# The norm of the first expert pass folded for two groups at a time, and the zero rows written earlier

## The chip, the cores and the metric

The kernel runs on one core of a Trainium2 chip. The metric is the time of one execution on the device, in microseconds (us). The core's engines run side by side: TensorE (PE, with its weight loads shown as PEld), VectorE (DVE), ScalarE (ACT), GpSimd (POOL) and SyncE (SP, which here only issues DMAs). They wait for one another by semaphores. Each engine takes its instructions strictly in the order in which they are written, so an instruction that waits holds up all that stand behind it on that engine.

## The reference

The input `x` has 64 sequences of 128 rows of 128 numbers. Two layers, each a gated attention to a context and a gated feed-forward part, are added to it in turn:

```
x = x + tanh(g_xattn[0]) * L0_xattn(layernorm(x), ctx)
x = x + tanh(g_ffn[0])   * L0_ffn(layernorm(x))
x = x + tanh(g_xattn[1]) * L1_xattn(layernorm(x), ctx)
x = x + tanh(g_ffn[1])   * L1_ffn(layernorm(x))
```

The change touches the second line, a mixture of experts over the 64 x 128 = 8192 rows:

```
logits = xf @ gate_w.T
topw, topi = top_k(softmax(logits), 2)       # two of 8 experts for each row
topw = topw / topw.sum(-1)
eo  = (silu(xf @ wg[e]) * (xf @ wu[e])) @ wd[e]
y   = sum over a row's two experts of topw * eo
shared = silu(xf @ swg) * (xf @ swu) @ swd
return y + shared
```

## The kernel before

The program is one long sequence of phases: A is the first attention, B the experts, C and D the second layer. All phases keep `X`, the 8192 rows, in on-chip memory as 64 blocks of 128 rows, and work in **groups** of four blocks (512 rows): 16 groups, numbered 0 to 15.

Phase B has two passes. The **first pass** goes once over the 16 groups. For each group it normalizes the rows, transposes them, computes the router's logits and the two picks of each row, ranks the rows of each expert (a running count `run` is carried from group to group), runs the shared expert, and computes the keys and values of the second layer's attention. It also copies each normalized row twice into `routed_rows`, a buffer in device memory that is sorted by expert: GpSimd does that with indirect DMAs, one for each block and pick, so eight for each group ("scatters" below). The **second pass** takes 40 tiles of 512 rows out of that buffer, one expert for each tile, and writes the results to `routed_out`; phase C gathers them. An expert's last tile reads past its rows, so behind the end of every expert's rows, and in one spare tile, zero rows have to be written before the second pass loads its first tile.

Nothing but the order of the written code sets the order of the work. Each engine has a function `group(k)`, called for k = 0 to 18; within it the pieces of neighbouring groups are woven together: in step k the group k is started (its moments, its norm), group k-1 is transposed and routed, group k-2 goes through the shared expert, and group k-3 is scattered. The steps in question:

- **moments(k)** on VectorE (L296 to L306): statistics of the four blocks, then minus the mean (`lnB_negmean`) and the variance plus epsilon (`lnB_vareps`). It comes early in step k, after `lower(k-3, 2)` and `weights(k-2)` and ahead of `places(k-2)` (the rows' places in the sorted buffer, `b_slots`) and `x_lower(k-1)` (L1470, `b_xl`).
- **fold(k-1)** on GpSimd (`lean_pool`, L313 and L315): the power -1/2 of `lnB_vareps` gives `lnB_rstd`, and a product gives `lnB_shift`. It stands between the two halves of step k's eight scatters (L1418).
- **apply(k)** on ScalarE (L322) writes the normalized rows `b_xnw` with that scale and shift. It comes near the end of ScalarE's step k.
- **x_transposes(k)** on TensorE (L984) come near the end of its step k, and ScalarE's `x_upper(k)` (`b_xh`) and VectorE's `x_lower(k)` (`b_xl`) split the transposed rows at the start of step k+1.

The scale and shift have two slots, one for even and one for odd groups. After the last group VectorE's `table()` (L1569 to L1601) turns the final counts into the experts' ends (`b_end_i`, its first instruction) and into the table of tiles (`b_src_i`, its last). SyncE waits for the table, reads each expert's end into a register, issues the eight zero writes (L947) and the spare one (L949), waits for them and for all scatters to land, and only then loads the first tiles (L934).

Of the kernel before, what the change touches and what calls it, by code (L numbers as in the profile page):

```python
# [15 lines left out]
P = 128  # L16
# [25 lines left out]
def flamingo_gated(nc, x, ctx_tokens, mask, g_xattn, g_ffn, W, diagonal, gate_w, wg, wu, wd, swg, swu, swd,  # L42
# [13 lines left out]
    def sem(name):  # L56

        s = nc.alloc_semaphore(name=name)
        sems_of_phase.append(s)
        return s  # L60
# [13 lines left out]
    with top:  # L74
# [208 lines left out]
        def lean_sems(tag):  # L283
            return [sem(f"{tag}_{what}") for what in ("stats", "pair", "moments", "rstd", "shift", "normed")]

        def lean_tiles(stack, tag):
            return (sb(stack, f"{tag}_stats", [P, 2, GB, 6]), sb(stack, f"{tag}_mv", [P, 2, GB, 2]),
                    sb(stack, f"{tag}_vareps", [P, 2, GB]), sb(stack, f"{tag}_rstd", [P, 2, GB]),
                    sb(stack, f"{tag}_shift", [P, 2, GB]), sb(stack, f"{tag}_negmean", [P, 2, GB]))
# [420 lines left out]
        with ExitStack() as st:  # L710
# [55 lines left out]
            hx = sb(st, "b_hx", [P, 2, GT], F32R)  # L766
            ysb = sb(st, "b_ysb", [P, GT])
            ln = lean_tiles(st, "lnB")

            cnt = sb(st, "b_cnt", [P, E])  # L770
            cq = sb(st, "b_cq", [P, E])
# [43 lines left out]
            eup_h = sem("b_expert_upper")  # L815
            eup_l = sem("b_expert_lower")
            lnB = lean_sems("b_ln")
            kv_loaded = sem("b_key_weights_loaded")
            wkvT_done, wkvT_ready = sem("b_key_weights_T_done"), sem("b_key_weights_T_ready")
            ctx_loaded = [sem("b_ctx_loaded_even"), sem("b_ctx_loaded_odd")]  # L820
# [75 lines left out]
            with nc.Block() as block:  # L896
                @block.sync
                def _(sp):
# [21 lines left out]
                    for g in range(NG):  # L920
                        store_keys(g)
                        store_values(g)
                        if g + 2 < NG:
                            load_context(g + 2)

                    def source_of(t):
                        return sp.value_load(src_i[0:1, bass.ds(t, 1)], min_val=0, max_val=SPARE)
# [12 lines left out]
                        sp.dma_start(ys[bass.ds(t * TT, TT), :].rearrange("(p c) d -> p (c d)", c=TC),  # L940
                                     yw[:, i % 2, :, :].rearrange("p c d -> p (c d)")).then_inc(t_stored[i % 2], 16)

                    sp.wait_ge(zeros_ready, 1)
                    sp.wait_ge(table_ready, 1)
                    for e in range(E):
                        end = sp.value_load(end_i[0:1, e:e + 1], min_val=0, max_val=SPARE - TT)
                        sp.dma_start(xs[bass.ds(end, TT), :].rearrange("(p c) d -> p (c d)", c=TC), zeros[:, :])\  # L947
                          .then_inc(padded, 16)
                    sp.dma_start(xs[SPARE:SPARE + TT, :].rearrange("(p c) d -> p (c d)", c=TC), zeros[:, :])\  # L949
                      .then_inc(padded, 16)  # L950
                    sp.wait_ge(padded, 16 * (E + 1))
                    for s in range(SLOTS):
                        sp.wait_ge(scattered[s], 16 * 2 * GB * len(range(s, NG, SLOTS)))
# [432 lines left out]

                @block.gpsimd
                def _(pool):
                    pool.iota(iota_i[:, :], pattern=[[1, E]], base=0, channel_multiplier=0)
                    pool.iota(base_i[:, :], pattern=[[CAP, E]], base=0, channel_multiplier=0)  # L1390
                    pool.iota(tile_i[:, :], pattern=[[1, TILES]], base=0, channel_multiplier=0).then_inc(consts_i, 1)
# [7 lines left out]
                    pool.tensor_copy(one[:, :], ones_f[:, :])  # L1399
                    pool.wait_ge(tri_step, 2)  # L1400
                    pool.tensor_copy(tri[:, :], tri_f[:, :]).then_inc(tri_ready, 1)
                    def fold(g):
                        lean_pool(pool, g, g % 2, ln, lnB)

                    def fill():
                        pool.memset(zeros[:, :], 0.0).then_inc(zeros_ready, 1)
# [16 lines left out]
                    def group(k):  # L1423
                        if on(k - 3):
                            scatter(k - 3, 1)
                        if on(k - 1):
                            fold(k - 1)
                        if k == 2:
                            fill()
                        if on(k - 3):  # L1430
                            scatter(k - 3, 0)
# [28 lines left out]
                def _(v):  # L1460
# [105 lines left out]
                    def table():  # L1566

                        last = run[:, NG % 2, :]
                        v.tensor_copy(end_i[:, :], last)  # L1569
                        v.tensor_tensor(cnt[:, :], last, base8[:, :], ALU.subtract).then_inc(tstep, 1)  # L1570
                        v.wait_ge(tstep, 1)
                        v.tensor_scalar(cq[:, :], cnt[:, :], 1.0 / TT, (TT - 1.0) / TT - 0.5 + 0.5 / TT,
# [80 lines left out]
                    def group(k):  # L1653
                        if on(k - 3):
                            lower(k - 3, 2)
                        if on(k - 2):
                            weights(k - 2)
                        if on(k):
                            moments(k)
                        if k == 0:  # L1660
                            constants()
                        if k == 1:
                            shared_up_lower()
                        if on(k - 2):
                            places(k - 2)
                        if k == NG - 1 + 2:
                            table()
                        if on(k - 1):
                            x_lower(k - 1)
                        if k == 1:  # L1670
                            shared_down_lower()
                        if on(k - 2):
                            mul(k - 2, 0)
                        if 0 <= k - 2 < E:
                            expert_lower(k - 2)
                        if on(k - 2):
                            mul(k - 2, 1)
                            lower(k - 2, 0)
                        if on(k - 3):
                            add_y(k - 3)  # L1680
                        if on(k - 1):
                            pick(k - 1)
                        if on(k - 2):
                            mul(k - 2, 2)
                        if on(k - 1):
                            masks(k - 1)
                        if on(k - 2):
                            lower(k - 2, 1)
# [1365 lines left out]
```

## Time and profile before

| | us |
|---|---|
| median of 3 runs | 1156.54 (1153.14 to 1156.83) |
| the profiled execution's own time | 1158.96 |
| its span in the trace | 1157.3 |
| PE busy | 989.0 (85%) |
| DVE busy | 937.8 (81%) |
| ACT busy | 766.5 (66%) |
| POOL busy | 620.9 (54%) |
| the 128 scatters (L1418) on POOL | 125.0 busy, 47.5 idle ahead of them |
| the 16 powers of phase B (L313) | 20.5 |

"Busy" is the time in which an engine executes; the share is of the whole span, over phases with different limits, so the stretch that matters has to be looked at by itself. The first pass lies between about 117 us (the first statistics of phase B) and 320 us (the last scatter); the second pass begins with the load at 327.5 us.

### The profile page before, as it was taken

The numbers are of one execution on the slowest core, as the hardware profiler recorded it, in microseconds if no ns is written. First come the engines' busy times: TensorE is split into PE (matmuls) and PEld (weight loads), VectorE is DVE, ScalarE is ACT, GpSimd is POOL, SyncE is SP. The second block draws the span as 40 slices with busy tenths as digits, with TensorE's granted clock in tenths as the row PEclk, the third lists the DMA queues.
The fourth block names the chain that finished last, engine by engine and source line by source line (L and its number), as shares of the span: only waits on it lengthen the run. The fifth ranks groups of instructions, "written<-read, shape, count | busy, mean of one in ns | idle before, by whom it ended". The sixth has DMA issues, their size and how long they took to land.

```text
span 1157.3 us, 22607 instructions
## 1 busy us (share of the span) xinstructions
PE 989.0 (85%) x6235; PEld 745.0 (64%) x6273; DVE 937.8 (81%) x3093; ACT 766.5 (66%) x1638; POOL 620.9 (54%) x718
## 2 busy tenths in 40 slices
PE   4886698888749999962799999999999988999997
PEld 3665576767537888851466666666666666777775
DVE  4996699888747888866889988998989867888885
ACT  3664687766537777732477777777777756777775
POOL 2220478787724444446578888888886353323220
PEclk9998799999969999985699999999999999999998
DMA  3546432323368888832122211222121000010000
GB/s 105 134 130 143 125 92 83 91 82 92 115 188 269 271 281 279 277 107 46 27 38 39 39 35 32 39 38 38 35 35 26 1 1 10 19 29 19 20 28 28
DMA packets 129716, 100.91 MB, mean 87 GB/s; under 512 B 64600, under 2 KB 107392, under 8 KB 129616
## 3 DMA queue, kind: packets, MB, share of 16 engines
q1 hardware_dynamic: 115664, 57.31, 18.9%
q0 software_dynamic: 13952, 42.42, 12.4%
q8 instruction: 44, 0.72, 0.3%
q14 instruction: 56, 0.46, 0.1%
HBM read 43.57 MB, written 30.56 MB: 64 GB/s over the span
## 4 chain that ended last, share of the span: by engine, by line
PE 23%; DVE 13%; POOL 8%; issue 7%; ACT 3%; DMA 1%; DVEq 0%; POOLq 0%; ACTq 0%
PE c_psS L2272 3%; PE c_psS L2273 3%; PE c_psS L2274 3%; POOL c_yr L2545 3%; PE c_bA L2175 3%; POOL c_ln_rstd L313 3%; DVE c_ln_stats L296 2%; PE c_psO L2119 2%; DVE c_mx L2736 2%; PE c_psS L2093 2%; POOL c_yr L2553 1%; ACT c_n L322 1%; DVE c_sc L2744 1%; PE c_bB L2144 1%; DVE d_hm L2957 1%
## 5 line engine op out<-in xcount | busy, mean ns | idle before, releaser
L2545 POOL DMA_INDIRECT c_yr<-routed_out,homes x128 | 134.7, 1052 | 40.8 <-issue 38.4
L1418 POOL DMA_INDIRECT routed_rows<-b_xnw,b_slots x128 | 125.0, 977 | 47.5 <-issue 36.1
L322 ACT ACTIVATE c_n<-c_y,c_ln_shift,c_ln_rstd 128x128 f32<-128x128 f32 x192 | 79.1, 488 | 35.8 <-POOL c_ln_shift L315 35.7
L1445 POOL TENSOR_TENSOR b_hl<-b_hf,b_hh 128x512 fp32r<-128x512 f32 x40 | 51.6, 1290 | 87.9 <-ACT b_hh L1350 87.9
L313 POOL TENSOR_TENSOR c_ln_rstd<-c_ln_vareps,half_neg 128x4 f32<-128x4 f32 x64 | 67.6, 1056 | 46.1 <-DVE c_ln_vareps L306 45.5
L2272 PE MATMUL c_psS<-d_wkh,d_xl 128*128 128x512 f32 x192 | 88.6, 461 | 0.7
L2632 POOL TENSOR_TENSOR lnD_rstd<-lnD_vareps,half_neg 128x4 f32<-128x4 f32 x16 | 16.2, 1014 | 121.6 <-DVE lnD_vareps L306 121.6
L2491 ACT ACTIVATE c_kbd<-c_kbd,d_big,d_hsc 128x512 f32<-128x512 f32 x64 | 52.0, 813 | 38.8 <-DVE d_hsc L2963 38.8
L2273 PE MATMUL c_psS<-d_wkl,d_xh 128*128 128x512 f32 x192 | 76.4, 398 | 0.0
L2274 PE MATMUL c_psS<-d_wkh,d_xh 128*128 128x512 f32 x192 | 76.2, 397 | 0.0
L2175 PE MATMUL c_bA<-c_l2T,c_hT 128*128 128x128 f32 x512 | 62.2, 275 | 4.2 <-issue 2.4
L2175 PEld LDWEIGHTS c_bA<-c_l2T,c_hT 128*128 128x128 f32 x512 | 61.1, 192 | 0.4
L2093 PE MATMUL c_psS<-c_kbd,c_qT 64*128 64x308 f32 x256 | 53.3, 494 | 7.9 <-DVE c_sc L2744 7.1
L2353 ACT ACTIVATE c_pT<-c_psP 103x384 f32<-103x384 f32 x128 | 55.1, 485 | 6.6 <-PE c_psP L2106 6.2
L2119 PE MATMUL c_psO<-c_pT,c_vp 103*64 103x128 f32 (+1 forms) x768 | 57.5, 286 | 0.2 <-ACT c_pT L2353 0.2
L2119 PEld LDWEIGHTS c_psO<-c_pT,c_vp 103*64 103x64 f32 (+1 forms) x768 | 41.7, 139 | 24.6 <-issue 21.0
L2106 PEld LDWEIGHTS c_psP<-ident,c_pr 128*103 128x103 f32 x384 | 47.6, 173 | 15.4 <-issue 9.1
L2106 PE MATMUL c_psP<-ident,c_pr 128*103 128x128 f32 x384 | 55.2, 281 | 0.0
L2736 DVE TENSOR_REDUCE c_mx<-c_psS 128x8 f32<-128x616 f32 x64 | 50.8, 793 | 4.4 <-PE c_psS L2093 4.4
L2753 DVE TENSOR_REDUCE c_sm<-c_pr 128x8 f32<-128x616 f32 x64 | 50.3, 786 | 4.9 <-ACT c_pr L2345 3.9
L2957 DVE TENSOR_REDUCE d_hm<-c_kbd 128x1 f32<-128x512 f32 x64 | 43.7, 683 | 12.9 <-ACT c_kbd L2484 12.1
L2744 DVE TENSOR_TENSOR c_sc<-c_psS,c_mx 128x616 f32<-128x616 f32 x64 | 50.9, 795 | 1.1
(395 smaller groups left out, 3264.6 us busy)
## 6 DMA issues: line engine op xcount, KB each, us to landing
b_wc<-b_we POOLq DMA_DIRECT2D x40, 624.0 KB, 4.0
b_xnw<-routed_rows SPq DMA_DIRECT2D x40, 258.0 KB, 4.0
routed_out<-b_yw SPq DMA_DIRECT2D x40, 256.0 KB, 2.6
X<-in_x SPq DMA_DIRECT2D x16, 256.0 KB, 3.1
out_x<-X SPq DMA_DIRECT2D x16, 256.0 KB, 2.3
ctxs<-in_ctx SPq DMA_DIRECT2D x16, 154.0 KB
mski<-in_mask_BxS_if SPq DMA_DIRECT2D x16, 154.0 KB, 4.3
ctxv<-in_ctx SPq DMA_DIRECT2D x16, 154.0 KB
```

The costliest lines, as they stand in the source:

```text
L313: pool.tensor_tensor(rstd_t, vareps, half_neg[:, :], ALU.pow).then_inc(rstd, 1)
L322: i = act.activation(dst(b), src(b), ACT.Identity, bias=shift_t[:, slot, b:b + 1], scale=rstd_t[:, slot, b:b + 1])
L1418: pool.indirect_dma_start(out=xs, out_offset=bass.IndirectOffsetOnAxis(ap=slots[:, c, g * GB + b:g * GB + b + 1], axis=0), in_=xnw[:, g % ...
L2093: i = pe.matmul(psS[:, k, 0:HB], qT[half, slot, b * P:(b + 1) * P], kbd[half, slot, b, k * HB:(k + 1) * HB], start=True, stop=True)
L2106: i = pe.transpose(psP[0:CH, k, c * P:(c + 1) * P], pr[:, b % 2, at_key:at_key + CH], ident[:, :])
L2119: i = pe.matmul(psO[k * DB:(k + 1) * DB, b * P:(b + 1) * P], vp[0:chunk[c], slot, b, k, c, :], pT[0:chunk[c], b % 2, k, c, :], start=(c == ...
L2175: i = pe.matmul(at(bA, b), hT[:, f, b * P:(b + 1) * P], l2T[:, f, :], start=False, stop=(b == GB - 1 and f == FT - 1))
L2272: pe.matmul(psH[b % 2][:, :], lo, wkh[:, k, :], start=False, stop=False)
L2273: pe.matmul(psH[b % 2][:, :], h, wkl[:, k, :], start=False, stop=False)
L2274: i = pe.matmul(psH[b % 2][:, :], h, wkh[:, k, :], start=False, stop=(k == TAPS - 1))
L2545: pool.indirect_dma_start(out=yr[:, g % 2, c, b, :], out_offset=None, in_=ys, in_offset=bass.IndirectOffsetOnAxis(ap=homes[:, c, g * GB + ...
L2736: v.tensor_reduce(mx[:, b % 2, :].rearrange("p (k h) -> p k h", k=2), s4, AX.X, ALU.max)\
```

## The change

Two things are changed. First, GpSimd computes power and shift of two groups in one instruction each: `fold_pair(g)` for the even groups g works on both slots at once (128x8 in place of 128x4), with a constant tile of that size that is filled at the start of the phase. It waits until the moments of both groups are there (`moments` at g + 2), and it stands where `fold(g)` stood. VectorE's moments(1) move from step 1 to step 0, ahead of `constants()`; all other moments stay where they are. Second, the zero writes: the spare tile is written during the first pass, after group 3's keys and values are stored, and the eight others wait for the experts' ends (`end_ready`) where they waited for the table.

```diff
                         if g + 2 < NG:
                             load_context(g + 2)
+                        if g == 3:
+                            sp.wait_ge(zeros_ready, 1)
+                            sp.dma_start(xs[SPARE:SPARE + TT, :].rearrange("(p c) d -> p (c d)", c=TC), zeros[:, :])\
+                              .then_inc(padded, 16)
...
-                    sp.wait_ge(zeros_ready, 1)
-                    sp.wait_ge(table_ready, 1)
+                    sp.wait_ge(end_ready, 1)
                     for e in range(E):
                         end = sp.value_load(end_i[0:1, e:e + 1], min_val=0, max_val=SPARE - TT)
                         sp.dma_start(xs[bass.ds(end, TT), :].rearrange("(p c) d -> p (c d)", c=TC), zeros[:, :])\
                           .then_inc(padded, 16)
-                    sp.dma_start(xs[SPARE:SPARE + TT, :].rearrange("(p c) d -> p (c d)", c=TC), zeros[:, :])\
-                      .then_inc(padded, 16)
+                    sp.wait_ge(table_ready, 1)
                     sp.wait_ge(padded, 16 * (E + 1))
...
                 def _(pool):
+                    pool.memset(half_neg2[:, :, :], -0.5).then_inc(half_ready, 1)
+                    pool.wait_ge(half_ready, 1)
...
-                    def fold(g):
-                        lean_pool(pool, g, g % 2, ln, lnB)
+                    def fold_pair(g):
+
+                        _, _, vareps, rstd_t, shift_t, negmean = ln
+                        _, _, moments, rstd, shift, _ = lnB
+                        pool.wait_ge(moments, g + 2)
+                        pool.tensor_tensor(rstd_t[:, :, :], vareps[:, :, :], half_neg2[:, :, :], ALU.pow).then_inc(rstd, 1)
+                        pool.wait_ge(rstd, g // 2 + 1)
+                        pool.tensor_tensor(shift_t[:, :, :], negmean[:, :, :], rstd_t[:, :, :], ALU.mult)\
+                            .then_inc(shift, 2)
...
                     def group(k):
                         if on(k - 3):
                             scatter(k - 3, 1)
-                        if on(k - 1):
-                            fold(k - 1)
+                        if on(k - 1) and (k - 1) % 2 == 0:
+                            fold_pair(k - 1)
...
-                        v.tensor_copy(end_i[:, :], last)
+                        v.tensor_copy(end_i[:, :], last).then_inc(end_ready, 1)
...
-                        if on(k):
+                        if on(k) and k != 1:
                             moments(k)
                         if k == 0:
+                            moments(1)
                             constants()
```

How GpSimd's instructions stand at the start of phase B, before the change (`b_one`, `b_tri`: constants; `routed_rows` x4 or x8: scatters):

```order
L1399 CAST b_one<-b_ones_f 128x128
L1401 CAST b_tri<-b_tri_f 128x128
L313 TENSOR_TENSOR lnB_rstd<-lnB_vareps,half_neg 128x4
L315 TENSOR_TENSOR lnB_shift<-lnB_negmean,lnB_rstd 128x4
L313 TENSOR_TENSOR lnB_rstd<-lnB_vareps,half_neg 128x4
L315 TENSOR_TENSOR lnB_shift<-lnB_negmean,lnB_rstd 128x4
L1406 MEMSET b_zeros 128x516
L1409 CAST b_hx<-b_zeros 128x512 x2
L1418 DMA routed_rows<-b_xnw,b_slots 70144x129 x4
L313 TENSOR_TENSOR lnB_rstd<-lnB_vareps,half_neg 128x4
L315 TENSOR_TENSOR lnB_shift<-lnB_negmean,lnB_rstd 128x4
L1418 DMA routed_rows<-b_xnw,b_slots 70144x129 x8
```

And after it, at the same place (`b_half_neg` is the new constant tile):

```order
L1406 CAST b_one<-b_ones_f 128x128
L1408 CAST b_tri<-b_tri_f 128x128
L1414 TENSOR_TENSOR lnB_rstd<-lnB_vareps,b_half_neg 128x8
L1416 TENSOR_TENSOR lnB_shift<-lnB_negmean,lnB_rstd 128x8
L1420 MEMSET b_zeros 128x516
L1423 CAST b_hx<-b_zeros 128x512 x2
L1432 DMA routed_rows<-b_xnw,b_slots 70144x129 x4
L1414 TENSOR_TENSOR lnB_rstd<-lnB_vareps,b_half_neg 128x8
L1416 TENSOR_TENSOR lnB_shift<-lnB_negmean,lnB_rstd 128x8
L1432 DMA routed_rows<-b_xnw,b_slots 70144x129 x16
```

One power and one shift now stand for two, and 16 scatters stand between two folds, where there were eight; the first four scatters stay ahead of the fold of groups 2 and 3, as they stood ahead of group 2's.

VectorE in step 3, where the moments of group 3 are made, before (`b_kk`: the picks of group 1; `b_hl`: lower halves of the shared expert; the two rows of `b_xnw`: the weights of group 1):

```order
L1507 TENSOR_TENSOR b_kk<-b_k 128x32
L1548 TENSOR_TENSOR b_hl<-b_hf,b_hh 128x512
L1548 TENSOR_TENSOR b_hl<-b_hf,b_hh 96x512
L1532 TENSOR_SCALAR b_xnw<-b_ew,b_hg 128x4
L1533 TENSOR_SCALAR b_xnw<-b_ew,b_hg 128x4
L296 BN_STATS lnB_stats<-X 128x6 x4
L300 BN_AGGR lnB_mv<-lnB_stats 128x2 x4
L305 TENSOR_SCALAR lnB_negmean<-lnB_mv 128x4
```

And after:

```order
L1521 TENSOR_TENSOR b_kk<-b_k 128x32
L1562 TENSOR_TENSOR b_hl<-b_hf,b_hh 128x512
L1562 TENSOR_TENSOR b_hl<-b_hf,b_hh 96x512
L1546 TENSOR_SCALAR b_xnw<-b_ew,b_hg 128x4
L1547 TENSOR_SCALAR b_xnw<-b_ew,b_hg 128x4
L296 BN_STATS lnB_stats<-X 128x6 x4
L300 BN_AGGR lnB_mv<-lnB_stats 128x2 x4
L305 TENSOR_SCALAR lnB_negmean<-lnB_mv 128x4
```

Nothing moved there but the line numbers: the moments of an odd group are made at the same place in VectorE's order as before, behind all of the work of the group before it.

## Rows read from the trace of the kernel before

**Rows 1.** Page, busy time, share of the span and instructions of each engine

```profile
PE 989.0 (85%) x6235; PEld 745.0 (64%) x6273; DVE 937.8 (81%) x3093; ACT 766.5 (66%) x1638; POOL 620.9 (54%) x718
```

**Rows 2.** Chain of waits, its earliest piece: start us, us, what

```profile
512.45 2.68 POOL c_yr L2545
```

**Rows 3.** Busy time by stretch, one group: us, engines, PEclk, DMA share, GB/s

```profile
282.63:294.35 11.72, 10.16 (x63) 8.08 (x62) 9.78 (x45) 7.87 (x18) 9.31 (x11) 1.00 0.28 87
```

**Rows 4.** Timeline of POOL, first pass: start us, us, engine, instruction [idle before <-releaser]

```profile
118.75 1.02 POOL L313 TENSOR_TENSOR lnB_rstd<-lnB_vareps,half_neg 128x4 f32<-128x4 f32 x1 [0.18 <-DVE lnB_vareps L306]
...
280.80 1.39 POOL L313 TENSOR_TENSOR lnB_rstd<-lnB_vareps,half_neg 128x4 f32<-128x4 f32 x1
...
291.55 0.96 POOL L1418 DMA_INDIRECT routed_rows<-b_xnw,b_slots  x1 [0.30 <-issue]
292.53 1.38 POOL L313 TENSOR_TENSOR lnB_rstd<-lnB_vareps,half_neg 128x4 f32<-128x4 f32 x1
...
294.35 1.03 POOL L1418 DMA_INDIRECT routed_rows<-b_xnw,b_slots  x1 [0.16 <-issue]
...
318.86 0.96 POOL L1418 DMA_INDIRECT routed_rows<-b_xnw,b_slots  x1 [0.30 <-issue]
```

**Rows 5.** Timeline of DVE, late in the first pass

```profile
273.86 0.69 DVE L1470 TENSOR_TENSOR b_xl<-b_psT,b_xh 128x512 fp32r<-128x512 f32 x1 [0.69 <-ACT b_xh L1220]
...
282.19 0.85 DVE L296 BATCH_NORM_STATS2 lnB_stats<-X 128x6 f32<-128x128 f32 x4
...
283.57 0.16 DVE L306 TENSOR_SCALAR lnB_vareps<-lnB_mv 128x4 f32<-128x4 f32 x1
...
285.58 0.69 DVE L1470 TENSOR_TENSOR b_xl<-b_psT,b_xh 128x512 fp32r<-128x512 f32 x1 [0.69 <-ACT b_xh L1220]
```

**Rows 6.** Timeline of PE and ACT around one group's norm

```profile
282.31 0.39 PE L1042 MATMUL b_psY<-b_hh,b_dsh 128*128 128x512 f32 x1
...
282.56 1.65 ACT L322 ACTIVATE b_xnw<-X,lnB_shift,lnB_rstd 128x128 f32<-128x128 f32 x4 [1.96 <-POOL lnB_shift L315]
...
284.26 0.66 PE L984 MATMUL b_psT<-ident,b_xnw 128*128 128x128 f32 x4 [1.56 <-ACT b_xnw L322]
```

**Rows 7.** Timeline of DVE, early in the first pass

```profile
145.06 0.38 DVE L306 TENSOR_SCALAR lnB_vareps<-lnB_mv 128x4 f32<-128x4 f32 x1
...
166.35 0.16 DVE L306 TENSOR_SCALAR lnB_vareps<-lnB_mv 128x4 f32<-128x4 f32 x1
```

**Rows 8.** POOL by line and shape: count | busy us, mean ns | idle before

```profile
L1445 POOL TENSOR_TENSOR b_hl<-b_hf,b_hh 128x512 fp32r<-128x512 f32 x40 | 51.6, 1290 | 87.9 <-ACT b_hh L1350 87.9
...
L315 POOL TENSOR_TENSOR lnB_shift<-lnB_negmean,lnB_rstd 128x4 f32<-128x4 f32 x16 | 3.6, 225 | 1.3
```

**Rows 9.** Timeline of PE in phase C, a pause

```profile
962.77 0.59 PE L2269 MATMUL c_psS<-d_cb,d_ones_bf 128*128 128x512 bf16 x1 [2.46 <-ACT d_xh L2477]
```

**Rows 10.** Busy time by stretch, around pauses of PE (columns as in Rows 3)

```profile
962.00:963.00 1.00, 0.23 (x2) 0.26 (x2) 1.00 (x2) 0.92 (x2) 0.00 (x0) 0.59 0.00 0
...
965.00:966.00 1.00, 1.00 (x5) 0.81 (x4) 0.55 (x3) 0.00 (x0) 0.00 (x0) 0.70 0.00 0
...
336.00:340.00 4.00, 4.00 (x18) 3.13 (x16) 2.76 (x4) 2.84 (x7) 0.49 (x1) 0.81 0.00 0
```

**Rows 11.** Timeline of DVE, SP and PE, from the counts to the second pass

```profile
306.51 0.30 DVE L1569 CAST b_end_i<-b_run 128x8 int32<-128x8 f32 x1
...
311.67 8.79 SPq L947 DMA_DIRECT2D routed_rows<-b_zeros  x8
...
327.50 2.56 SPq L934 DMA_DIRECT2D b_xnw<-routed_rows  x3
...
330.28 1.09 PE L1119 MATMUL b_psT<-ident,b_xnw 128*128 128x128 f32 x4 [12.11 <-DMA b_xnw<-routed_rows]
```

**Rows 12.** Waits of SP's queue, 304 to 330 us: total us, times, longest

```profile
SPq L956 <- DMA routed_rows<-b_xnw,b_slots: 2.6, 1, 2.6
```

**Rows 13.** DMA issues by line: count, median us from issue to landing

```profile
routed_rows<-b_xnw,b_slots POOLq DMA_INDIRECT x128, 2.5
```

More of the change, by code:

```diff
@@ L768, in flamingo_gated @@
             ln = lean_tiles(st, "lnB")
+            half_neg2 = sb(st, "b_half_neg2", [P, 2, GB])
             cnt = sb(st, "b_cnt", [P, E])
@@ L817, in flamingo_gated @@
             lnB = lean_sems("b_ln")
+            half_ready = sem("b_half_neg_ready")
+            end_ready = sem("b_ends_ready")
             kv_loaded = sem("b_key_weights_loaded")
```

## The prediction

> **What bounds the kernel now.** The busy shares of the whole span come first: GpSimd is the least busy engine, 54% [rows 1]. That is an average over phases and says nothing about the first expert pass. The chain of waits doesn't either: its earliest piece is at 512.45 us, in phase C [rows 2]. So I read the first pass (117 to 320 us) from its timeline. One late group takes 11.72 us; PE is busy for 10.16 of it at the full clock (1.00), DVE for 9.78, POOL for 9.31 [rows 3]. POOL still sets the pace: its scatters follow each other with a gap of 0.30 us marked "issue", so it waits for nobody [rows 4], while ScalarE stands 1.96 us ahead of each norm until POOL's shift comes, and PE 1.56 us ahead of the transposes until ScalarE has applied it [rows 6]. From one scatter's end (292.51) to the next one's start (294.35) a fold costs 1.84 us, against 0.30 between two scatters [rows 4]: 1.54 us in each group, and that is what the change goes for.
>
> The other three engines follow closely. From 145.44 to 166.51 (ends of the two vareps rows), ahead of the stretch in which POOL dictates, two groups took 21.07 us, 10.54 each [rows 7]. So a group can gain 1.18 us at most before DVE and PE bind.
>
> **The change part by part.**
>
> *The folds.* A pair drops one fold (1.54 us). What the power of 128x8 costs isn't in the trace. The same tile's product takes 0.225 us, and a product of 128x512 1.29 [rows 8]: plain columns cost about 2 ns each. The power of 128x4 took 1.02 us where it waited for DVE (at 118.75) and 1.38 to 1.39 later [rows 4]. In the new order POOL will wait for DVE, so 1.02 is the base. If all of the 0.80 us above a plain product is a fixed cost, 128x8 costs 1.02; if it goes by column, 1.02 + 0.80 = 1.82. A loss of the base below 1.02 has no reason. I take 1.82, since the rows price columns and show no start-up of that size (the product's whole cost is 0.225).
> The Trainium skill's page "GPSIMD Engine Reference" (section 3.1, the side-by-side cycle accounting) puts ordinary two-input work at about 2.6 cycles for each element and core; by it the four more columns would cost about 0.01 us (an estimate from that page), and the total would be that of the lower bound. The trace agrees with it for the product and not for the power, which takes 1.02 us on the same tile.
>
> *The new wait.* This is the step that decides. The fold of a pair waits for the moments of the odd group, and these stay where they were: behind the whole of DVE's work on the group before. In the trace the power of group 14 starts at 280.80 [rows 4], while the moments of group 15 start at 282.19 and end at 283.73 [rows 5], 2.93 us later. DVE can't bring them earlier, for it is busy up to them. POOL holding is harmless by itself; behind its fold only scatters are queued. But ScalarE's apply, PE's transposes and DVE's `b_xl` of the even group hang on the fold. Let M be the end of the odd group's vareps. Then: about 0.1 us to the power's start, 1.82 power, 0.37 from its end to ScalarE's start (282.19 to 282.56), so ScalarE starts at M + 2.29; from there it is 1.70 to the transposes and 3.02 to `b_xl` [rows 4 to 6]. So `b_xl` starts at M + 5.31, where it now starts at M + 1.85 (283.73 to 285.58). DVE loses 3.46 us in each odd step (2.66 with the short power). In the even step nothing waits for POOL.
>
> *What a pair then takes.* By DVE: M to `b_xl` 5.31, from a `b_xl` to the end of the next moments 9.87 (273.86 to 283.73 [rows 5]), and one undisturbed group of 10.54: 25.7 us, against 2 x 11.72 = 23.44 now. With the short power 24.9.
> PE is nearly as tight: its last matmul before the transposes ended at 282.70, and they come at M + 3.99 = 287.72, so its pause in each odd step grows from 1.56 to 5.0 us (4.2 with the short power). Pauses of 1.56 leave the clock at 1.00 [rows 3, 6]. After a pause of 2.46 us in phase C the granted clock fell to 0.50 (2.4 to 1.2 GHz) at about 962.2 and came back at about 965.6, 2.8 us after PE resumed [rows 9, 10]. So I count 2.8 us at half speed in each odd step, 1.4 us of PE's work. PE then needs 10.16 + 1.4 = 11.6 us from one transposes to the next, and 1.32 more until `b_xl` can start (284.26 to 285.58): 12.9 us. DVE gets there 1.32 + 9.87 + 1.16 (the places, 283.73 to 285.58 less 0.69 idle) = 12.4 us after the transposes; so 0.5 of it shows. A pair: 26.2 us, or 25.4.
> The Trainium skill's page "TensorE: Matmul & The Clock Gate" (section on the oscillation in real kernels) speaks against this change in the same way: a pause that returns in every turn of a loop makes the clock fall each time, so the loss is paid per turn and not once. In phase C the trace agrees; in the first pass no run yet shows it.
>
> *The start.* moments(1) now runs ahead of `constants()` and the first fold waits for it: 1.54 us (282.19 to 283.73 for one moments [rows 5]) plus 0.80 of the longer power: 2.34 us later, and all up to group 3 with it. Its moments end at 145.44 + 2.34 = 147.8.
>
> *The sum for the pass.* From there six pairs to group 15's moments: 147.8 + 6 x 26.2 = 305.0, against 283.73. Then POOL's tail: 28 scatters stand behind the last fold. Before, 20 took 294.35 to 319.82 = 25.5 us, 1.274 each; so 305.0 + 2.4 (wait, power, shift, gap) + 35.7 = 343.1, against 319.82: **23.3 us later**. With the short power: 147.0 + 152.4 = 299.4, + 1.6 + 35.7 = 336.7: 16.9 later.
>
> *The zero writes.* Now: last scatter ends at 319.82, the first tile load starts at 327.50, 7.68 us later [rows 4, 11]. In between SP waited 2.6 us for scatters to land [rows 12], with the zero writes (started at 311.67, eight in 8.79 us) in flight beside them; a scatter otherwise lands 2.5 us after its issue [rows 13]. After, the ends are known 24 us behind the last moments as now (306.81 - 283.73 = 23.1, a little more by the longer odd step), the eight writes take 9 us, and POOL's scatters end 38 us behind the moments: the writes are done some 5 us before. What is late next is the landing of the last scatter. Bounds: nothing gained (the scatters' own landing was the last wait) and 7.68 - 2.5 = 5.2. I take 3.3: the landing gets its normal length, but the first tile load then meets POOL's weight loads, which now have a head start. The spare tile's write sits in SP's queue during the pass, where it delays only stores and context loads with slack: nothing.
>
> **Sum.** 23.3 - 3.3 = 20.0 us on the profiled execution's 1158.96 (16.9 - 3.3 = 13.6 with the short power). The median of the runs before is 1156.54, 2.4 below that execution; on it the forecast is **1177 us** (1170 with the short power). Nothing behind the pass changes.
>
> **The rivals.**
> 1. *POOL stays the bound* (faster). If DVE brought the odd moments 2.9 us earlier, a pair would save two folds of 1.84 less one of 0.44 + 1.82 and one gap of 0.30, 1.12 us (1.92 with the short power). Over six pairs and with the 3.3 of the tail: 10 to 15 us less, 1142 to 1147. For it: POOL has no idle time now. Against it: the 2.93 us of [rows 4, 5], and DVE's fixed order.
> 2. *The clock holds* through the longer pause. Then PE loses nothing and a pair takes 25.7 or 24.9, over six pairs 3.0 us less than the forecast: 1174, or 1167. For it: the pause stands between dense stretches; against it [rows 9, 10].
> 3. *The clock comes back late.* After 330.28 PE worked at half speed until some 337.5 (336 to 340 has 0.81) [rows 10, 11], 7.2 us. With 5 us instead of 2.8, 1.1 us more are lost in each of six pairs: 1183; with 7.2, 2.2 more: 1190.
> 4. *It cancels.* The wait is partly absorbed, because the odd step catches up on PE's and DVE's slack, and pairs take 23.7: start and wait (+ 3.9) against the tail's 3.3: 1157.
>
> **How the numbers follow.** The forecast gets 0.54 (0.34 with the long power, 0.20 with the short one), rival 2 0.20, rival 3 0.14, rival 1 0.07, rival 4 0.05. The likeliest is 1177. The range goes from the lower end of rival 2 with 4 us off for a shorter group than 10.54 late in the pass, 1163, to the far end of rival 3, 1190; that leaves out about 0.15. A measurement of this kernel can tell about 0.3% (3.5 us) from no change: faster 0.07, same 0.05, slower 0.88.
>
> **What would show it.** In the changed kernel's profile: seven powers of POOL with an idle time of about 4 us ahead of them, released by DVE's `lnB_vareps`, and the power's mean (1.02 or 1.82); ScalarE's apply waiting for the shift in eight groups in place of fourteen, for 4 to 5 us each; PE pausing 4 to 5 us in every odd step, with a granted clock under 1.00 in part of it; odd groups of 15 to 16 us and even ones of 10.5; the zero writes done before the last scatter, and the tile load some 4 us behind it. If POOL's powers start without idle time ahead of them, the decisive step is wrong and rival 1 holds.

## The result and the profile after

The changed kernel takes 1184.18 us, the median of four runs (1181.29 to 1185.04), against 1155.86 us for the kernel before (four runs): a ratio of 1.0246, 95% interval 1.0226 to 1.0266. The forecast was 1177 us with a range of 1163 to 1190. The direction and the mechanism came as predicted; the loss is 28 us where 20 were counted.

The page of the changed kernel, busy time and granted clock by slice:

```profile
PE 1005.8 (85%) x6273; PEld 756.7 (64%) x6273; DVE 934.2 (79%) x3093; ACT 767.9 (65%) x1638; POOL 613.6 (52%) x703
...
PEclk9997788888878999996599999999999999999998
```

GpSimd has 15 instructions less than in [rows 1], and PE is busy 17 us longer with the same program: the six slices in the middle of the first expert pass (148 to 325 us) show a clock of 8 where the kernel before had 9 there.

The waits of the first pass (165 to 320 us of the changed kernel): engine, line waited for: us in total, times, longest.

```profile
ACT b_xnw L322 <- POOL lnB_shift L1416: 32.0, 6, 5.3
PE b_psT L989 <- ACT b_xnw L322: 30.2, 6, 5.3
DVE b_xl L1484 <- ACT b_xh L1225: 28.8, 6, 4.8
...
POOL lnB_rstd L1414 <- DVE lnB_vareps L306: 23.8, 6, 4.3
```

Read from the bottom up this is one chain: POOL's merged power waits for VectorE's moments of the odd group, and ScalarE, PE and VectorE itself wait one behind the other for what comes of it, six times in this window, some 4 to 5 us each. POOL, which waited for nobody late in the pass before the change [rows 4], now does.

POOL's timeline in the changed kernel (start us, us, engine, instruction, idle before and releaser):

```profile
145.42 1.68 POOL L1414 TENSOR_TENSOR lnB_rstd<-lnB_vareps,b_half_neg 128x8 f32<-128x8 f32 x1 [5.08 <-DVE lnB_vareps L306]
...
172.69 1.67 POOL L1414 TENSOR_TENSOR lnB_rstd<-lnB_vareps,b_half_neg 128x8 f32<-128x8 f32 x1 [4.25 <-DVE lnB_vareps L306]
...
308.70 1.67 POOL L1414 TENSOR_TENSOR lnB_rstd<-lnB_vareps,b_half_neg 128x8 f32<-128x8 f32 x1 [3.27 <-DVE lnB_vareps L306]
...
342.37 1.48 POOL L1432 DMA_INDIRECT routed_rows<-b_xnw,b_slots  x1 [0.31 <-issue]
...
347.95 0.96 POOL L1432 DMA_INDIRECT routed_rows<-b_xnw,b_slots  x1 [0.30 <-issue]
```

The power of 128x8 takes 1.67 us, against 1.02 for 128x4 [rows 4]. Six pairs, from 145.42 to 308.70, take 163.28 us, 27.2 each, where two late groups took 23.44.

One pair, through the engines in the order of the chain:

```profile
170.84 0.40 PE L1047 MATMUL b_psY<-b_hh,b_dsh 128*128 128x512 f32 x1
...
172.44 0.16 DVE L306 TENSOR_SCALAR lnB_vareps<-lnB_mv 128x4 f32<-128x4 f32 x1
...
174.79 1.65 ACT L322 ACTIVATE b_xnw<-X,lnB_shift,lnB_rstd 128x128 f32<-128x128 f32 x4 [5.33 <-POOL lnB_shift L1416]
...
176.49 1.11 PE L989 MATMUL b_psT<-ident,b_xnw 128*128 128x128 f32 x4 [5.25 <-ACT b_xnw L322]
...
178.27 0.69 DVE L1484 TENSOR_TENSOR b_xl<-b_psT,b_xh 128x512 fp32r<-128x512 f32 x1 [4.79 <-ACT b_xh L1225]
```

The same four transposes took 0.66 us in [rows 6] and take 1.11 here. The stretches of this pair say why (us, busy time of PE, PEld, DVE, ACT and POOL with counts, PEclk, DMA share, GB/s):

```profile
172.69:199.99 27.30, 22.03 (x124) 17.69 (x124) 20.66 (x94) 18.28 (x42) 17.40 (x18) 0.87 0.27 84
...
173.00:174.00 1.00, 0.00 (x0) 0.00 (x0) 0.41 (x3) 0.00 (x0) 1.00 (x1) 0.91 0.00 0
174.00:180.00 6.00, 3.51 (x11) 2.93 (x12) 1.73 (x4) 4.31 (x9) 4.46 (x6) 0.50 0.28 80
180.00:181.00 1.00, 1.00 (x5) 0.77 (x4) 0.41 (x3) 0.80 (x2) 0.70 (x2) 0.68 0.83 291
```

PE has nothing from 171.24 on. Its granted clock falls to 0.50 (1.2 of 2.4 GHz) at about 173.8, and is back at 1.00 at about 180.6 (0.68 on average from 180 to 181), 4.1 us after PE resumed. Every pair shows this, with a mean clock of 0.87 or 0.88 and the clock back 4.1 to 4.8 us after PE resumed.

The end of the pass (SP's queue and PE):

```profile
336.40 8.69 SPq L953 DMA_DIRECT2D routed_rows<-b_zeros  x8
...
348.90 1.70 POOL L1452 DMA_DIRECT2D b_wc<-b_we  x3
...
351.66 5.39 SPq L941 DMA_DIRECT2D b_xnw<-routed_rows  x4
...
357.26 1.09 PE L1124 MATMUL b_psT<-ident,b_xnw 128*128 128x128 f32 x4 [9.30 <-DMA b_xnw<-routed_rows]
```

The zero writes are now done before the last scatter, and the first tile load starts 2.75 us behind the last scatter's end (348.91) in place of 7.68 [rows 4, 11]. But it lands 5.60 us after its issue, where it took 2.78 [rows 11].

To compare the sums, both kernels are counted from the start of the phase's first norm, since the phase before it ended 1.9 us apart. Kernel before, then changed kernel:

```profile
117.02 0.87 DVE L296 BATCH_NORM_STATS2 lnB_stats<-X 128x6 f32<-128x128 f32 x4 [0.96 <-PEq L65]
```

```profile
115.14 0.88 DVE L296 BATCH_NORM_STATS2 lnB_stats<-X 128x6 f32<-128x128 f32 x4 [0.96 <-PEq L65]
```

| Term of the sum | predicted us | measured us | from |
|---|---|---|---|
| start, to the moments of group 3 | +2.3 | +1.8 | 30.2 in place of 28.4 |
| six pairs | +18.9 | +25.0 | 163.28 in place of 138.29 |
| moments of group 15 to the last scatter's end | +2.0 | +4.2 | 40.3 in place of 36.1 |
| last scatter's end to PE's first tile transposes | -3.3 | -2.1 | 8.35 in place of 10.46 |
| sum | +20.0 | +28.9 | 242.1 in place of 213.3 |

(The moments end 0.09 us ahead of the power: 172.60 and 172.69. Counted from moments to moments, the six pairs of the kernel before took 23.05 us each, as its early groups were shorter than its late ones.) The profiled execution is 26.1 us longer than that of before (1185.04 and 1158.96): 28.9, less the 1.9 by which this phase began earlier, less 0.9 behind it.

### The profile page after: what moved, and what is told of

It is laid out like the page before. It is cut to its first block, busy times and chain, and to the rows that moved or that the text cites. A ratio compares the mean times of both kernels' runs of the same rounds, so it can differ in the third digit from the quotient of the medians.

```text
span 1183.3 us, 22638 instructions
## 1 busy us (share of the span) xinstructions
PE 1005.8 (85%) x6273; PEld 756.7 (64%) x6273; DVE 934.2 (79%) x3093; ACT 767.9 (65%) x1638; POOL 613.6 (52%) x703
## 4 chain that ended last, share of the span: by engine, by line
PE 22%; DVE 13%; POOL 8%; issue 7%; ACT 3%; DMA 1%; DVEq 0%; POOLq 0%; ACTq 0%
PE c_psS L2288 3%; PE c_psS L2289 3%; PE c_psS L2287 3%; POOL c_yr L2560 3%; POOL c_ln_rstd L313 3%; PE c_bA L2190 2%; DVE c_ln_stats L296 2%; PE c_psO L2134 2%; DVE c_mx L2751 2%; PE c_psS L2108 2%; POOL c_yr L2568 1%; ACT c_n L322 1%; DVE c_sc L2759 1%; PE c_bB L2159 1%; DVE d_hm L2972 1%
```

## The experiments

Theory: the merged fold must wait for the odd group's moments; the wait delays VectorE and lets PE's clock fall, and that is the whole loss. Rivals: the merged work itself costs; the zero writes cost; the wait alone costs and the clock nothing.

**zeros_only: the zero writes alone.** The kernel before with the part of the diff on SP and `end_i`; the folds stay single.

> The kernel before with the zero writes of the change alone (spare tile during the pass, the eight others as soon as the ends are known), all folds as before. If the zero writes in flight kept the last scatters from landing, the first tile load starts about 3 us behind the last scatter instead of 7.68, but lands later beside the weight loads: 1 to 4 us faster in all, about 0.998. If the scatters' own landing was the last wait, or the weight loads eat the gain: no change (within 1 us).

Measured: 1153.94 us, ratio 0.9992 (0.9978 to 1.0005). The tail of its trace (POOL, SP, PE):

```profile
319.69 1.69 POOL L1441 DMA_DIRECT2D b_wc<-b_we  x3
...
322.44 5.42 SPq L939 DMA_DIRECT2D b_xnw<-routed_rows  x4
...
328.04 1.09 PE L1122 MATMUL b_psT<-ident,b_xnw 128*128 128x128 f32 x4 [10.99 <-DMA b_xnw<-routed_rows]
```

From the last scatter's end it is 8.35 us to PE's transposes, as in the changed kernel, 2.1 less than before. About 1 us of it reaches the time, and the interval does not separate that from nothing. This part of the change neither costs nor brings much.

**fold_only: the merged folds alone.** The changed kernel with the zero writes back in their old place.

> The changed kernel with the zero writes put back as they were before: the paired folds alone. If the loss is all in the wait for the odd group's moments: the changed kernel's time plus what the zero writes give, 1184 to 1188 us. If the zero writes during the pass (the spare tile in SyncE's queue) were part of the loss: below 1182.

Measured: 1187.02 us, ratio 1.0276 (1.0254 to 1.0298). Its powers run from 146.53 to 309.53: six pairs in 163.0 us. All of the loss is here. (The 2.8 us above the changed kernel would be what the zero writes bring, but the intervals of the two overlap.)

**wait_only: the wait without the merge.** The kernel before, with its sixteen single folds, and one line:

```
 def fold(g):
+    if g % 2 == 0:
+        pool.wait_ge(lnB[2], g + 2)      # the next group's moments
     lean_pool(pool, g, g % 2, ln, lnB)
```

> The kernel before, 16 folds of 128x4, with nothing merged; only the fold of an even group also waits for the next group's moments. If the wait makes the loss: a pair takes 5.0 (wait, power of 1.02, shift, apply, transposes) + 11.1 + 10.5 = 26.6 us, the pass grows by some 24 us, 1178 to 1184 us in all. If the doubled power or the merging makes it, the wait alone costs little: 1157 to 1162.

Measured: 1185.44 us, ratio 1.0268 (1.0246 to 1.0291). POOL's powers of two even groups, and PE's clock in one pair:

```profile
171.91 1.04 POOL L313 TENSOR_TENSOR lnB_rstd<-lnB_vareps,half_neg 128x4 f32<-128x4 f32 x1 [2.79 <-DVE lnB_vareps L306]
...
198.73 1.04 POOL L313 TENSOR_TENSOR lnB_rstd<-lnB_vareps,half_neg 128x4 f32<-128x4 f32 x1 [3.97 <-DVE lnB_vareps L306]
```

```profile
173.00:179.00 6.00, 3.98 (x12) 3.31 (x13) 2.13 (x5) 4.58 (x10) 4.60 (x6) 0.50 0.34 97
```

It came about 1 us above its range, and tells the rivals apart: nothing is merged here, and the loss is that of the changed kernel. The wait is the cause.

**filler: 24 idle matmuls in PE's pause.** Ahead of the even groups' transposes PE multiplies operands that lie ready; the results are not used.

```
 def x_transposes(g):
+    if g >= 2 and g % 2 == 0:
+        pe.wait_ge(k_ready, g)
+        for n in range(FILLERS):
+            pe.matmul(psT[:, 0:256], wsh[:, 0, 0:P], wsh[:, 1, 0:256], start=True, stop=True)
     pe.wait_ge(normed, g + 1)
```

> The changed kernel with 24 extra matmuls of 256 columns on PE ahead of each even group's transposes (from group 2 on), about 3.5 us of work in the pause, into a bank that the transposes then overwrite; nothing else is changed. If the fall of the clock costs about 1.6 us of each pair (transposes at half speed 0.5, the rest behind them 1.1), the clock stays at 1.00 in the pass and a pair takes 25.7 us: about 10 us less than the changed kernel, 1173 to 1176. If the lost clock is hidden by DVE: no change, 1183 to 1186.

Measured: 1183.13 us, ratio 1.0254 (1.0227 to 1.0282): no gain. One of its pauses, and the clock behind it:

```profile
170.12 3.04 PE L989 MATMUL b_psT<-b_wsh 128*128 128x256 f32 x24
175.54 0.66 PE L994 MATMUL b_psT<-ident,b_xnw 128*128 128x128 f32 x4 [2.39 <-ACT b_xnw L322]
```

```profile
173.00:176.90 3.90, 1.51 (x10) 1.24 (x9) 0.04 (x1) 2.79 (x7) 2.67 (x5) 0.99 0.08 24
176.90:180.10 3.20, 3.20 (x13) 2.52 (x12) 2.78 (x7) 3.20 (x8) 2.59 (x3) 0.50 0.70 218
```

The 2.39 us that were left of the pause still made the clock fall, only later, when PE was busy again. So this run did not answer its question as a whole. Its pairs do. Three of them (columns as in [rows 3]):

```profile
171.73:198.86 27.13, 24.74 (x150) 20.43 (x150) 20.77 (x94) 18.14 (x42) 17.71 (x18) 0.94 0.27 85
198.86:228.67 29.81, 27.42 (x147) 22.46 (x147) 20.92 (x94) 18.15 (x42) 17.67 (x19) 0.83 0.22 69
228.67:253.78 25.11, 22.90 (x148) 18.95 (x147) 19.92 (x91) 15.74 (x34) 18.81 (x18) 1.00 0.26 81
```

Of the six, the clock stayed at 1.00 in three, which took 25.1 to 25.6 us, and fell in three, which took 26.7 to 29.8. The length of the pause does not sort them: 1.92, 2.04 and 2.00 us were left where the clock stayed, 2.39, 2.39 and 1.83 where it fell. (The profiled execution, 1178.97 us, is the fastest of the four.)

**filler_long: 36 of them.** `FILLERS = 36`, nothing else.

> The changed kernel with 36 matmuls of 256 columns (results unused) ahead of each even group's transposes in place of the 24 of filler, so that at most about 1 us of PE's pause should be left where 2.4 us were left there. My theory (the clock's fall costs 1.3 to 1.7 us a pair, the wait alone the rest): the clock stays at 1.00 in these steps, a pair takes about 25.6 us where it took 27.2, and the time is 1173 to 1178. Rival: the pause's length alone sets the pair, the clock's fall is hidden beside VectorE's work, and the time is again 1182 to 1187.

Measured: 1172.93 us, ratio 1.0160 (1.0136 to 1.0184), 11.3 us under the changed kernel. POOL's first and last power of the six pairs, the fillers with the transposes behind them, and one pair's clock:

```profile
145.45 1.67 POOL L1419 TENSOR_TENSOR lnB_rstd<-lnB_vareps,b_half_neg 128x8 f32<-128x8 f32 x1 [5.08 <-DVE lnB_vareps L306]
...
297.90 1.67 POOL L1419 TENSOR_TENSOR lnB_rstd<-lnB_vareps,b_half_neg 128x8 f32<-128x8 f32 x1 [1.71 <-DVE lnB_vareps L306]
...
169.47 4.48 PE L989 MATMUL b_psT<-b_wsh 128*128 128x256 f32 x36
174.88 0.66 PE L994 MATMUL b_psT<-ident,b_xnw 128*128 128x128 f32 x4 [0.93 <-ACT b_xnw L322]
```

```profile
145.45:171.07 25.62, 25.01 (x166) 20.97 (x165) 20.57 (x94) 18.18 (x42) 18.72 (x19) 1.00 0.25 79
```

With 0.93 us of pause left the clock stays at 1.00, though PE does useless work all the while. A pair takes 152.45 / 6 = 25.4 us in place of 27.2: the fall of the clock costs 1.8 us a pair, 10.8 in six. The three pairs of filler in which the clock stayed agree within 0.01 us with the same pairs here (25.62, 25.11 and 25.18 there). What is left above 23.44 (2.0 a pair) goes with the wait itself.

**early_moments: the wait taken away.** The changed kernel; VectorE makes the moments of both groups of a pair in the even step, a whole step before the fold is due.

```
-if on(k) and k != 1:
+if on(k) and k % 2 == 0:
     moments(k)
+    moments(k + 1)
 if k == 0:
-    moments(1)
     constants()
```

> The changed kernel with one edit: the moments of both groups of a pair are made in VectorE's even step, so the odd group's moments end a whole step before the merged fold is due. My theory (the merged fold is slow because it waits for the odd moments, and the clock falls behind that wait): the waits of 4 to 5 us ahead of the powers go, PE's granted clock stays near 1.00 in the first pass, and a pair is set by POOL's scatters again: two folds of 1.84 us and a gap of 0.30 less in exchange for about 2.5 us of one merged fold, 0.9 to 1.2 us less for each of six pairs than the 23.44 of the kernel before; with a start that is 1.7 us later and a tail that is 1 us shorter 1148 to 1153 us. Rival: two moments in one step make VectorE late for b_xl (3.1 us in one piece), the pair takes 23.5 or more, and the time is 1155 to 1160.

Measured: 1158.48 us, ratio 1.0031 (1.0014 to 1.0048). The waits are gone and so are 26 us of the 28, which shows the cause from the other side. But nothing is gained over the kernel before: the time fits the rival's number, and its reason does not hold. POOL again runs without idle time ahead of its powers, and six pairs from 141.62 to 282.34 take 23.45 us each. What POOL saves on folds goes into its scatters. By line, 145 to 282 us: count | busy us, mean ns | idle before; and one scatter with VectorE's work beside it:

```profile
L1432 POOL DMA_INDIRECT routed_rows<-b_xnw,b_slots x96 | 97.3, 1013 | 30.7 <-issue 29.4 <-DVE b_xnw L1547 0.9 <-DVE b_slots L1538 0.3
```

```profile
231.72 1.38 POOL L1432 DMA_INDIRECT routed_rows<-b_xnw,b_slots  x1 [0.30 <-issue]
...
231.58 0.69 DVE L1562 TENSOR_TENSOR b_hl<-b_hf,b_hh 128x512 fp32r<-128x512 f32 x1
```

The same row of the kernel before has a mean of 969 ns and 27.1 us idle for 94 scatters. Here 19 of 100 scatters take over 1.04 us, up to 1.46, and beside these 19 VectorE's `b_hl` runs for 6.9 us in all, no less than beside the other 81. The profiled execution (1156.63 us) is one of the fastest of its twelve, so the trace explains the time of before, and not all of the 3 us that the median lies above it.

**moments_only: the same move without the merge.** The kernel before with the zero writes and the moved moments.

> The kernel before with the zero writes of the change and with both moments of a pair in VectorE's even step, but with one fold a group as before. It tells what the moved moments and the zero writes are worth without the merged fold: by my theory POOL keeps its pace of 11.72 us a group and the time is that of the kernel before, 1153 to 1157, so that what early_moments is faster than this is the merged fold alone. Rival: the order of the moments itself slows or speeds up VectorE, and this kernel differs from the kernel before by 3 us or more.

Measured: 1156.19 us, ratio 1.0009 (0.9993 to 1.0025). The move and the zero writes together are worth nothing, and early_moments is no faster than this: even without its wait, the merged fold brings nothing.

**one_input: early_moments with `b_hl` replaced.** A cause for the long scatters was open.

```
-v.tensor_tensor(hl[0:m, j, :], hf[0:m, j, :], hh[0:m, j, :].bitcast(F32), ALU.subtract)
+v.bn_stats(one_in[0:m, ST * g + j, :], hf[0:m, j, :])      # groups 1 to 15
```

> early_moments with one edit that changes the output: from the second group on the rest of the hidden rows' split (b_hl, a subtraction of two tiles in SBUF on VectorE) is left out, and a statistics instruction over one of the two tiles, about as long, stands in its place. In early_moments 19 of 100 scatters took 1.03 to 1.49 us in place of 0.96, most of them beside this subtraction, and they gave back what the merged fold saved. My theory (a scatter is held up while VectorE reads two SBUF tiles at once): only about 5 to 10 of 100 scatters are long, the pair shortens from 23.3 to about 22.8 us, and the time is 1154 to 1156, 3 us under early_moments. Rival: the long scatters have another cause (transfers, the queue), they stay near 19 in 100, and the time is that of early_moments, 1157 to 1160.

Measured: 1153.82 us, ratio 0.9972 (0.9961 to 0.9984), where early_moments had 1.0031. By line, 145 to 282 us, POOL's scatters and the instruction that stands in:

```profile
L1433 POOL DMA_INDIRECT routed_rows<-b_xnw,b_slots x96 | 93.1, 970 | 32.8 <-issue 31.0 <-DVE b_xnw L1548 1.5 <-DVE b_slots L1539 0.3
...
L1567 DVE BATCH_NORM_STATS2 b_one_input<-b_hf 128x6 f32<-128x512 f32 x24 | 16.4, 685 | 0.3
```

The long scatters fall to 8 of 102, the mean to that of before, and a pair to 23.04 us ((278.74 - 140.51) / 6). VectorE is busy just as long at that place. Two things differ: the subtraction reads two tiles in SBUF (the on-chip memory of the tiles) and writes 512 columns, the statistics read one and write 6. The trace of early_moments tells these apart. `b_hf` also writes 512 columns, but one of its two inputs lies in PSUM, where PE's products arrive: of the 20 scatters that begin while it runs (145 to 282 us) none takes over 0.96 us. And of the 13 that begin while the statistics run in one_input the longest takes 1.05. So it is the second tile in SBUF that holds a scatter up, 0.1 to 0.5 us at a time, and that ate the merged fold's gain. The Trainium skill's page "SBUF — State Buffer" (section "Who interferes with whom") says that a VectorE instruction with two SBUF inputs contends with a GpSimd instruction that reads SBUF; a scatter reads its row numbers there (`b_slots`), and this pair of runs agrees.

Why the kernel before, with the same subtraction, has only one scatter over 1.04 us is seen from when the two meet. In early_moments 13 scatters begin while `b_hl` runs, and take 1.03 to 1.46 us; 13 begin at least 0.22 us ahead of it, and take 0.95 to 0.96. In the kernel before 24 meet it, and 23 of them begin at least 0.31 us ahead of it and take 0.95 to 0.96, as this one:

```profile
170.53 0.96 POOL L1418 DMA_INDIRECT routed_rows<-b_xnw,b_slots  x1 [0.30 <-issue]
...
171.09 0.68 DVE L1548 TENSOR_TENSOR b_hl<-b_hf,b_hh 128x512 fp32r<-128x512 f32 x1
```

The one that begins beside a running `b_hl` takes 1.29. So POOL and VectorE run there in a phase in which scatters start first. In moments_only, which merges nothing, 8 of 92 start second and take 1.10 to 1.45: it is the moved moments that shift the phase, not the merge.

**early_weights: the first weight loads ahead of the last four scatters.** early_moments, with three instructions of POOL issued earlier.

```
 def group(k):
     if on(k - 3):
         scatter(k - 3, 1)
     ...
+    if k == NG + 2:
+        pool.wait_ge(eup_l, E)
+        pool.wait_ge(eup_h, E)
+        pool.wait_ge(table_ready, 1)
+        for t in range(3):
+            tile_experts(t, t)
     if on(k - 3):
         scatter(k - 3, 0)
```

> early_moments with the weight loads of the first three tiles issued on POOL ahead of the last four scatters instead of behind them. If the first tile load lands late (5.6 us behind its issue in the changed kernel, 2.8 before) because it meets these loads, it now lands in about 2.8 us, while the last scatters come some 2 to 3 us later: the time is that of early_moments within 1.5 us either way. Rival: the landing stays near 5.6 us, so that something else makes it long, and the time is 2 to 3 us above early_moments.

Measured: 1158.92 us, ratio 1.0032 (1.0018 to 1.0046), the time of early_moments. The weight loads, the first tile load and PE:

```profile
315.09 1.71 POOL L1455 DMA_DIRECT2D b_wc<-b_we  x3
...
325.39 3.65 SPq L941 DMA_DIRECT2D b_xnw<-routed_rows  x4
...
328.19 1.09 PE L1124 MATMUL b_psT<-ident,b_xnw 128*128 128x128 f32 x4 [9.71 <-DMA b_xnw<-routed_rows]
```

The load lands after 2.80 us; in early_moments (324.55 to 330.13) it took 5.58. The weight loads ahead of it are what makes it late.

**tiles_first: the weight loads behind the first tile load.** zeros_only, and POOL waits, ahead of its first three weight loads, for the same scatters and zero writes that SP waits for.

```
 pool.wait_ge(table_ready, 1)
+pool.wait_ge(padded, 16 * (E + 1))
+for s in range(SLOTS):
+    pool.wait_ge(scattered[s], 16 * 2 * GB * len(range(s, NG, SLOTS)))
 for t in range(3):
     tile_experts(t, t)
```

> The kernel before with the zero writes of the change (as zeros_only), and POOL holds the weight loads of the first three tiles until the last scatter and the last zero write have landed, so that SP's first tile load is issued ahead of them. In zeros_only the load came 5 us earlier behind the last scatter but landed 5.6 us after its issue, where it took 2.8 before; early_weights put 2.8 back by moving the weight loads further ahead. My theory (the load shares the transfer engines with the weight loads issued just ahead of it): it lands in about 2.8 us here too, the first tile's weights come in time for the gate product 3.5 us behind the transposes, and the time is 2 to 3 us below zeros_only, 1150 to 1152 (ratio to before about 0.9965). Rival: the weights land too late and take over as the wait, and the time is that of zeros_only or above, 1153 to 1156.

Measured: 1151.27 us, ratio 0.9958 (0.9945 to 0.9972). The same three places:

```profile
321.26 4.73 SPq L939 DMA_DIRECT2D b_xnw<-routed_rows  x4
...
322.14 0.59 POOL L1441 DMA_DIRECT2D b_wc<-b_we  x1 [4.11 <-issue]
...
324.00 1.09 PE L1122 MATMUL b_psT<-ident,b_xnw 128*128 128x128 f32 x4 [7.34 <-DMA b_xnw<-routed_rows]
```

The load lands after 2.74 us, the weights come in time for the product behind the transposes, and the kernel is 0.4% faster than the one before, from which zeros_only could not be told.

## Why the prediction was right, and where it was not

- *POOL sets the pace before, and the odd moments come 2.9 us behind its power.* Right, and it decided: wait_only and fold_only each bring the whole loss, and early_moments, which removes the wait, gives nearly all of it back.
- *The power of 128x8: 1.82 us.* 1.67 measured. The four further columns cost 0.65 us, 0.16 each, so the cost grows with the width, as chosen, but not in full: if the two widths lie on a line, some 0.4 us do not grow. (The row of 128x512 in [rows 8] is a subtraction and not a product, which changes nothing in the sum.) The Trainium skill's page "GPSIMD Engine Reference" (section 3.1), with its price for ordinary two-input work, would make it 1.03 (an estimate from that page); the measurement differs and decides.
- *M to `b_xl` 5.31, `b_xl` to the next moments 9.87, the even group 10.54.* Measured 172.60 to 178.27 = 5.67, 11.06 and 10.58. At full clock the sum holds: 25.7 predicted (25.6 with the power of 1.67), 25.4 in filler_long. This is rival 2's pair, and VectorE's chain was read rightly.
- *PE's clock falls in each odd step, at 2.8 us of half speed, of which 0.5 us shows.* The mechanism was right: the fall comes back in every pair. The Trainium skill's page "TensorE: Matmul & The Clock Gate" (section on the oscillation in real kernels) says that a wait in every turn of a loop makes the clock fall each time. The first pass agrees, in all six pairs; phase C, which the prediction named for it, shows in [rows 9, 10] a fall behind one pause, and not yet one in every turn. Its size was the step that failed. The clock came back 4.1 to 4.8 us after PE resumed, not 2.8, and filler_long puts the price at 1.8 us a pair. Two things were left out. The transposes themselves run at half speed, 1.11 us for 0.66, so `b_xl` starts 0.4 us later. And behind `b_xl` VectorE is no longer ahead of PE: it waits 0.8 and 0.3 us for products (before 181.17 and 182.79 us), so 1.2 us show where 0.5 were counted. So six pairs came out 25.0 us longer than before, not 18.9. Rival 3, which had the clock back after 5 us, came to 1183 by this same term, and that is nearly the time. That it is so near is in part luck: 5 us is a little too long, and the scatters and the zero writes below add 3.4 us that it does not have.
- *The start, 2.34 us.* 1.8 measured.
- *28 scatters at 1.274 us behind the last fold.* They took 311.20 to 348.91, 1.347 each: six of them 1.06 to 1.48 us long, and one gap of 1.23. That is 2.0 us that the sum lacks. Five of the six begin while `b_hl` runs (the one at 342.37 behind a `b_hl` from 342.34), the cause that one_input shows.
- *The zero writes, 3.3 us.* 2.1 in the trace, by the reason given there (the tile load meets the weight loads), at a higher price: 2.8 us. early_weights and tiles_first confirm the cause. In the time, the part alone brings 1 us or nothing.
- *Rival 1, 1142 to 1147 if the moments came early.* early_moments made them come early and took 1158. The rival's price was wrong too: it took POOL's scatters for fixed at one length, and they are not.
- *The signs.* Seven powers wait 3.3 to 5.1 us for `lnB_vareps`, as foreseen. An odd group takes 16.7 us (15 to 16 foreseen), an even one 10.6, and the tile load starts 2.75 us behind the last scatter (some 4 foreseen).

## What to carry to other kernels

When two iterations' work on one engine is merged, look at when the second one's input is ready, not at how much work is saved: merged work starts with the later input, and everything that hangs on the earlier one waits too. The pause that the wait opened in TensorE was paid twice here, once as the wait (2.0 us a pair) and once as the clock behind it (1.8), and most of the second part landed on VectorE, which waited for PE's first products. Before two transfers are moved together, see which of them the next stage needs first, and issue that one first.

## What the runs showed of the hardware

- The clock fell in each pair of the changed kernel, within a pause of 4.8 us or more, and came back 4.1 to 4.8 us after PE resumed. In filler it fell, with delay, behind pauses of 2.39 and 1.83 us: behind one of 2.39 the transposes still ran at 1.00, and the fall came 1.4 us after PE was at work again. It stayed at 1.00 behind pauses of 1.92 to 2.04 there, of 0.39 to 0.97 in filler_long and of 1.56 in the kernel before [rows 6]. PE kept busy with useless products took 11 us off the time.
- GpSimd's power costs 1.02 us for 128x4 where it waited for VectorE (up to 1.41 elsewhere in the kernel before) and 1.67 for 128x8, where the product over the same tiles takes 0.20 for either.
- An indirect scatter issued on GpSimd takes 0.96 us, and up to 1.5 if a VectorE instruction that reads two tiles in SBUF already runs as it begins; if the scatter begins 0.22 us or more ahead of it, 0.96 as well.
- A 258 KB tile load lands in 2.8 us, or in 5.4 to 5.6 with three weight loads of 624 KB issued up to 3 us ahead of it.
